# A written-out tail between attention and the second expert layer, and a first weight split shared by two engines

## The chip, the cores and the metric

The kernel runs on one core of a Trainium2 chip. The metric is device time in microseconds; of several runs the median counts. One run was taken with a profile, from which all rows below come.

## What is computed

Three blocks follow each other on 4096 tokens of 256 values: a mixture-of-experts layer, an attention over 1024 learned keys and values, and the same mixture-of-experts layer again with the same weights.

```python
x = L0_attn_inputs                                       # (8, 512, 256)
x = x + 0.5 * ffn(layernorm(x), Wg, W_in, W_out)
x = x + attn(layernorm(x), key_tokens, value_tokens)
x = x + 0.5 * ffn(layernorm(x), Wg, W_in, W_out)

# attn
g = gelu(x @ key_tokens.T)                               # (tokens, 1024)
out = g / norm(g) * sqrt(1024) @ value_tokens

# ffn: 8 experts, the best 2 of each token, 1280 places in an expert
probs = softmax(x @ Wg); top_vals, top_idx = top_k(probs, 2)
loc = place of each (token, choice) within its expert, first choices first
gates = top_vals where loc < 1280, normed to sum 1
hid = gelu(a) * g, where a, g = split(x_of_expert @ W_in)
y = sum of gates * (hid @ W_out), back in the order of tokens
```

## The kernel before

There is a program for each engine: SyncE (SP, the stores and plain loads), GpSimd (POOL), TensorE (PE), ScalarE (ACT) and VectorE (DVE). Each is an instruction list in an order fixed by hand, and semaphores tie them. Where a list waits, all that stands behind it on that engine waits too.

The tokens are handled in eight chunks of 512 (`CH` = 8), each as four tiles of 128. A number r from 0 to 15 counts the chunks that go through routing: 0 to 7 in the first expert layer, 8 to 15 in the second.

Routing a chunk is a strand over several engines. ACT norms the chunk (`norm_b`, L748) with scale and shift that GpSimd raises to a power (`power_b`, L325 and L332). TensorE transposes it in two halves into a PSUM bank (`xn_transposes`, L525). ACT copies both halves out (`xnT_copy`, L743). TensorE makes the logits (`router_logits`, L533). VectorE picks the best two experts and a running count (`route_choose`, L905 to L923). TensorE sums the count over partitions (`place`, L541 and L542). VectorE turns that into places and one-hot marks (`route_place` and `mark`, L962 to L941), of which ACT scales one part (`code_partitions`, L782). TensorE multiplies the marks (`marks`, L553), and VectorE adds the product to a table (`add_table`, L955). When the table of the last chunk is in, `route_rows` (L977 on) works out the row numbers `rows_in` (L987) by which GpSimd gathers tokens, and `gates` (L1006 on) the weights of both choices.

Attention runs 64 steps n, eight per chunk (`ATT_STEPS` = 64): `scores` (L676), gelu on ACT (L848), a high part on ACT (L852), a low part on VectorE (L1169), `values` (L687) three steps later (`ALAG` = 3), and a square on ACT (L861) that GpSimd adds to a sum of squares (L502). One chunk later TensorE sums these over partitions (`sum_squares`, L696), VectorE scales them (L1179), GpSimd takes a power (`power_norm`), VectorE adds the attention output to x (`add_attention`, L1151) and takes new statistics. Routing of chunk 8 + c - 2 lies in the steps of chunk c. All of this hangs on step numbers c and st in one loop per engine; so that the last chunks finish, the loops run on to c = CH + 2 with empty attention steps. The order of the work after the last attention step is then that of these step numbers.

The weights of an expert (1.5 MB) are loaded by SyncE into `w_raw`; ACT writes the high part of each quarter (`weights_hi`, L775), and another engine the low part, counted by the semaphore `w_split`. For experts 1 to 7 that engine is VectorE (`split_weights`, L1032); for expert 0 of each layer it is GpSimd (`split`, L348), in the first layer in steps c = 4 to 7 of the routing loop, in the second behind the last attention step.

An expert layer begins with eight gathers of tokens (`load_slots`, L370, two for each of four blocks of 256 rows), then gathers of gates (L378), then per block a gather of old sums (L386) and a scatter of new ones (L395), all issued by GpSimd. SyncE's list there is: store the gates (`store_gates`, L258), wait for `w_split`, load expert 1's weights (L243, L244), wait until four blocks of gathers have landed (L265), store the gates a second time, into the last two columns of `normed_tokens` (`add_gates`, L266). GpSimd waits for that last store before the gathers of the fifth block and the sums. VectorE's list is `route_rows`, `gates`, `experts`.

## Time and profile before

| | us |
|---|---|
| median of three runs | 1141.9 (1139.19 to 1143.58) |
| the profiled execution | 1137.53 |
| its span, first to last instruction | 1135.4 |
| TensorE busy | 1025.4 (90% of the span) |
| VectorE busy | 783.2 (69%) |
| GpSimd busy | 673.5 (59%) |
| ACT busy | 412.2 (36%) |

The page also gives the span in forty slices of 28.4 us, with the busy share of each engine in tenths:

```profile
## 2 busy tenths in 40 slices
PE   3766999899999999779999999559999999999996
...
DVE  3996767677677777545566665667687776777764
ACT  3632222222223232156777776322232232232221
POOL 4425766677677676435444444346767776776774
PEclk9956999999999999979999999669999999999999
```

The first three slices are the opening with the first routing; then comes the first expert layer, from about 475 us attention, from about 712 us the stretch in which the last two chunks are routed, and from about 750 us the second expert layer. Below, a row of a timeline is: start, duration, engine, line and operation, what is written from what with its shape, how many were merged into the row, and in brackets the idle time of that engine before it with what ended it.

### The profile page before, as it was taken

Reading aid. Unit: us, or ns where it says so; the run is one execution under the profiler, and the core shown is the slowest. Engines: PE = TensorE matmul, PEld = TensorE weight load, DVE = VectorE, ACT = ScalarE, POOL = GpSimd, SP = SyncE. Lnnn points to the kernel's source line nnn. Section 1 sums busy time; section 2 is a strip of 40 time slices with the busy share of each in tenths; the row PEclk is TensorE's granted clock in tenths of the full one; section 3 lists DMA queues with packets and bytes.
Section 4 is the critical chain, followed back from the end, with each engine's and each line's share of the span. In section 5 each row is a group of like instructions: output and inputs, shape, how many; then the busy total and the mean of one; then the engine's idle time right before and its main releaser. Section 6 shows DMA issues by size and latency. Waiting matters only on the chain. (4 is left out here: it accounts for less than half of the span.)

```text
span 1135.4 us, 22477 instructions
## 1 busy us (share of the span) xinstructions
PE 1025.4 (90%) x7922; PEld 992.7 (87%) x7922; DVE 783.2 (69%) x2350; ACT 412.2 (36%) x826; POOL 673.5 (59%) x698
## 2 busy tenths in 40 slices
PE   3766999899999999779999999559999999999996
PEld 3755999899999999668989899449999999999996
DVE  3996767677677777545566665667687776777764
ACT  3632222222223232156777776322232232232221
POOL 4425766677677676435444444346767776776774
PEclk9956999999999999979999999669999999999999
DMA  9524244242432422250111111132442333423220
GB/s 357 157 63 96 74 135 118 82 124 74 128 122 78 130 75 84 61 191 20 38 39 38 39 38 39 57 95 58 139 133 70 101 89 133 138 62 101 71 70 22
DMA packets 68605, 106.09 MB, mean 93 GB/s; under 512 B 20894, under 2 KB 51618, under 8 KB 68464
## 3 DMA queue, kind: packets, MB, share of 16 engines
q0 software_dynamic: 23680, 56.62, 17.6%
q1 hardware_dynamic: 44848, 48.44, 13.3%
q8 instruction: 48, 0.79, 0.3%
q14 instruction: 29, 0.24, 0.1%
HBM read 81.98 MB, written 37.95 MB: 106 GB/s over the span
## 5 line engine op out<-in xcount | busy, mean ns | idle before, releaser
L587 PE MATMUL bank<-xT,w_hl 128*128 128x256 f32 x3840 | 521.8, 286 | 5.3 <-DVE xT L1024 2.8
L587 PEld LDWEIGHTS bank<-xT,w_hl 128*128 128x128 f32 x3840 | 485.4, 193 | 6.2 <-DVE xT L1024 3.6
L793 ACT ACTIVATE act<-bank 128x256 f32<-128x256 f32 x320 | 122.6, 383 | 541.5 <-PE bank L587 541.5
L600 PE MATMUL bank<-w_hl,m_ring 128*128 128x256 f32 x1920 | 283.8, 284 | 12.1 <-DVE m_ring L1057 10.6
L600 PEld LDWEIGHTS bank<-w_hl,m_ring 128*128 128x128 f32 x1920 | 253.1, 192 | 14.9 <-DVE m_ring L1057 13.1
L1053 DVE TENSOR_TENSOR act<-act,bank 128x256 f32<-128x256 f32 x320 | 133.9, 418 | 131.1 <-ACT act L793 130.0
L370 POOL DMA_INDIRECT slots<-normed_tokens,cur_in x160 | 161.7, 1011 | 72.0 <-issue 34.8
L1057 DVE TENSOR_TENSOR m_ring<-act,m_ring 128x256 fp32r<-128x256 f32 x320 | 137.2, 429 | 10.9
L502 POOL TENSOR_TENSOR sqsum<-sqsum,sq 128x512 f32<-128x512 f32 x56 | 72.6, 1296 | 110.2 <-ACT sq L861 110.1
L386 POOL DMA_INDIRECT slots<-out_x,cur_out x80 | 85.2, 1066 | 45.2 <-issue 23.0
L386 POOL DMA_INDIRECT slots<-token_sums,cur_out x80 | 85.2, 1065 | 44.4 <-issue 23.0
L1055 DVE CAST m_ring<-act 128x256 fp32r<-128x256 f32 x320 | 103.2, 323 | 11.0
L395 POOL DMA_INDIRECT token_sums<-slots,cur_out x80 | 86.2, 1078 | 36.4 <-issue 23.2
L1169 DVE TENSOR_TENSOR w_hl<-act,w_hl 128x512 fp32r<-128x512 f32 x64 | 48.7, 761 | 84.4 <-ACT w_hl L852 84.4
L687 PEld LDWEIGHTS bank<-val,w_hl 128*128 128x128 f32 x768 | 100.3, 191 | 5.0
L676 PE MATMUL bank<-w_hl,keyT 128*128 128x512 f32 x384 | 103.8, 408 | 0.7 <-ACT w_hl L836 0.7
L1072 DVE SCALAR_TENSOR_TENSOR slots<-bank,slot_gate,slots 128x256 f32<-128x256 f32 x160 | 69.6, 476 | 49.2 <-DMA slots<-out_x,cur_out 13.3
L395 POOL DMA_INDIRECT out_x<-slots,cur_out x80 | 83.7, 1047 | 33.0 <-issue 22.9
L687 PE MATMUL bank<-val,w_hl 128*128 128x256 f32 x768 | 101.9, 283 | 0.0
L676 PEld LDWEIGHTS bank<-w_hl,keyT 128*128 128x128 f32 x384 | 70.1, 195 | 13.3 <-ACT w_hl L836 1.1
L325 POOL TENSOR_TENSOR rstd<-var,neg_half 128x4 f32<-128x4 f32 x32 | 33.3, 1041 | 59.5 <-DVE var L899 52.8
L569 PE MATMUL bank<-ident,slots 128*128 128x128 f32 x320 | 49.8, 280 | 14.2 <-DMA slots<-normed_tokens,cur_in 7.6
(135 smaller groups left out, 992.6 us busy)
## 6 DMA issues: line engine op xcount, KB each, us to landing
w_raw<-in_L_ffn_W_in SPq DMA_DIRECT2D x16, 1024.0 KB
normed_tokens<-xn SPq DMA_DIRECT2D x16, 516.0 KB, 3.9
w_raw<-in_L_ffn_W_out SPq DMA_DIRECT2D x16, 512.0 KB
x<-in_L_attn_inputs SPq DMA_DIRECT2D x8, 512.0 KB, 7.4
out_x<-x SPq DMA_DIRECT2D x8, 512.0 KB, 2.9
x<-token_sums SPq DMA_DIRECT2D x7, 512.0 KB, 7.4
slots<-normed_tokens,cur_in POOLq DMA_INDIRECT x160
slots<-token_sums,cur_out POOLq DMA_INDIRECT x80
```

The source lines that it names most:

```text
L370: nc.gpsimd.indirect_dma_start(out=slot_in[q % IN_BUFS][:, s, :], out_offset=None, in_=xnorm, in_offset=bass.IndirectOffsetOnAxis(ap=cur_i ...
L386: nc.gpsimd.indirect_dma_start(out=sum_rows[q % 2][:, s, :], out_offset=None, in_=sums[layer], in_offset=bass.IndirectOffsetOnAxis(ap=cur_ ...
L395: nc.gpsimd.indirect_dma_start(out=sums[layer], out_offset=bass.IndirectOffsetOnAxis(ap=cur_out[:, q // CPE, n:n + 1], axis=0), in_=sum_ro ...
L502: nc.gpsimd.tensor_tensor(sqsum[:, c % 2, :], sqsum[:, c % 2, :], sq[:, n % 2, :], ALU.add).then_inc(sq_added, 1)
L587: mm = nc.tensor.matmul(bank[s % 4][:, half * SW:(half + 1) * SW], w_in_hl[:, (q // CPE) % 2, a, kt, f0:f0 + P], xT[:, q % 2, c, kt, 0:SW] ...
L600: mm = nc.tensor.matmul(bank[4 + q % 2][:, sl * D:(sl + 1) * D], m_ring[:, s % 4, a, sl * P:(sl + 1) * P], w_out_hl[:, q // CPE, c, ft, :] ...
L676: mm = nc.tensor.matmul(bank[n % 2][:], keyT[:, a, kt, st * P:(st + 1) * P], aT[:, c % 2, b, kt, :], start=(m == 0 and kt == 0), stop=(m = ...
L687: mm = nc.tensor.matmul(bank[2 + 2 * (c % 2) + t // 2][:, (t % 2) * D:(t % 2 + 1) * D], ring[:, n % RING, a, t * P:(t + 1) * P], val[:, b, ...
L793: nc.scalar.activation(m_act[:, s % 4, :], bank[s % 4][:, 0:SW], ACT.Gelu).then_inc(gelu_done, 1)
L1053: nc.vector.tensor_tensor(h, h, bank[s % 4][:, SW:2 * SW], ALU.mult).then_inc(hid_done, 1)
L1055: nc.vector.tensor_copy(m_ring[:, s % 4, HI, :], h).then_inc(hid_hi, 1)
L1057: nc.vector.tensor_tensor(m_ring[:, s % 4, LO, :], h, m_ring[:, s % 4, HI, :].bitcast(F32), ALU.subtract).then_inc(hid_ready, 1)
```

## The change

Two edits. First, the loops of all five engines end with the last attention step (c up to CH - 1), and what came behind is written out as a list on each engine. On TensorE the last three `values` stand directly behind each other, then the sum of squares of chunk 7, the routing of chunk 14 and that of chunk 15. The second half of the transposes goes to a bank of its own (bank 2), so do the sums of squares (bank 3), the marks (bank 0) and the places (bank 1). On ACT two quarters of expert 0's weights come first, then the norm of chunk 14, its copies, two more quarters, then chunk 15. Second, GpSimd splits only quarters 0 and 1 of expert 0 in each layer; VectorE splits quarters 2 and 3 in a new function `split_first`, placed between `route_rows` and `gates`.

```diff
+        def xnT_bank(r, kt):
+            return bank[2] if r >= 2 * CH - 2 and kt == 1 else TP
+        def sumsq_bank(c):
+            return bank[3] if c == CH - 1 else RT
...
 # GpSimd, first layer
-                    split(0, 0, c - 4)
+                    if c < 6:
+                        split(0, 0, c - 4)
...
 # GpSimd, behind attention
-            for c in range(CH + 3):
+            for c in range(CH):
...
-                    if st == 1 and c == CH + 1:
-                        for m in range(PIECES):
-                            split(0, E, m)
...
+            split(0, E, 0)
+            power_norm(CH - 1)
+            split(0, E, 1)
+            power_b(2 * CH - 1)
             experts(1)
...
 # TensorE
+            for n in range(ATT_STEPS - ALAG, ATT_STEPS):
+                values(n)
+            pe.wait_ge(att_added, CH - 1)
+            sum_squares(CH - 1)
+            xn_transposes(2 * CH - 2, 0, tp_free)
+            xn_transposes(2 * CH - 2, 1, (att_added, CH - 1))
+            pe.wait_ge(agelu_done, ATT_STEPS)
+            marks(2 * CH - 3, bank[0])
+            pe.wait_ge(msq_ready, CH)
+            router_logits(2 * CH - 2)
+            place(2 * CH - 2, bank[1])
+            xn_transposes(2 * CH - 1, 0, (xnT_ready, KT * (2 * CH - 2) + 1))
+            xn_transposes(2 * CH - 1, 1, (xnT_ready, KT * (2 * CH - 2) + 2))
+            router_logits(2 * CH - 1)
+            pe.wait_ge(table_added, 2 * CH - 2)
+            marks(2 * CH - 2, bank[0])
+            pe.wait_ge(marks_ready, 2 * CH - 1)
+            place(2 * CH - 1, bank[1])
+            totals(1, bank[3])
+            pe.wait_ge(table_added, 2 * CH - 1)
+            marks(2 * CH - 1, bank[0])
...
 # ACT
-                    if st == 3 and c == CH:
-                        act_e.wait_ge(scores_done, ATT_STEPS)
-                        act_e.wait_ge(w_loaded, 32 * (E + 1))
-                        for m in range(PIECES):
-                            weights_hi(0, m)
...
+            act_e.wait_ge(w_loaded, 32 * (E + 1))
+            for m in range(2):
+                weights_hi(0, m)
+            norm_b(2 * CH - 2)
+            code_partitions(2 * CH - 3)
+            for kt in range(KT):
+                xnT_copy(2 * CH - 2, kt)
+            for m in range(2, PIECES):
+                weights_hi(0, m)
+            norm_b(2 * CH - 1)
+            code_partitions(2 * CH - 2)
+            for kt in range(KT):
+                xnT_copy(2 * CH - 1, kt)
+            code_partitions(2 * CH - 1)
...
 # VectorE
+            def split_first(layer):
+                for m in range(2, PIECES):
+                    cols = slice(m * WP, (m + 1) * WP)
+                    dve.wait_ge(w_hi, layer * E * PIECES + (m + 1))
+                    nc.vector.tensor_tensor(w_hl[:, 0, LO, cols], w_raw[:, cols], w_hl[:, 0, HI, cols].bitcast(F32),
+                                            ALU.subtract).then_inc(w_split, 1)
...
             route_rows(0, RT, bank[4])
+            split_first(0)
             gates(0)
...
-            for c in range(CH + 2):
+            for c in range(CH):
...
+            mean_square(CH - 1)
+            add_table(2 * CH - 3, bank[0])
+            attention_norm(CH - 1)
+            route_choose(2 * CH - 2)
+            route_place(2 * CH - 2, bank[1])
+            add_table(2 * CH - 2, bank[0])
+            route_choose(2 * CH - 1)
+            route_place(2 * CH - 1, bank[1])
+            route_rows(1, bank[3], bank[0])
+            split_first(1)
             gates(1)
```

`mean_square` and `attention_norm` hold what the loop's steps 3 and 4 held before (the scaling at L1179; the sum at L1151 and the statistics behind it).

## Rows read from the trace of the kernel before

**Rows 1.** Timeline (start us, us, engine line operation): TensorE between attention and second layer
```profile
706.49 4.47 PE L687 MATMUL bank<-val,w_hl 128*128 128x256 f32 x36
...
712.30 1.33 PE L553 MATMUL bank<-slots 128*128 128x160 bf16 x8 [0.90 <-DVE slots L941]
...
715.34 0.95 PE L696 MATMUL bank<-ones_col,sqsum 128*128 128x1 f32 x8
...
728.42 1.09 PE L525 MATMUL bank<-ident,xn 128*128 128x128 f32 x4
...
735.27 3.56 PE L533 MATMUL bank<-wg,xnT 128*128 128x8 f32 x16 [0.77 <-ACT xnT L743]
```

**Rows 2.** Timeline of VectorE, same stretch and start of second layer
```profile
713.66 0.49 DVE L955 TENSOR_TENSOR table<-table,bank 128x320 f32<-128x320 f32 x1 [1.42 <-PE bank L553]
...
717.62 1.66 DVE L1151 SCALAR_TENSOR_TENSOR x<-bank,rstd,x 128x256 f32<-128x256 f32 x4 [1.13 <-POOL rstd L325]
...
721.31 0.18 DVE L905 COPY logits<-bank 128x32 f32<-128x32 f32 x1
...
722.90 1.68 DVE L918 COPY onehot<-prefix 128x16 bf16<-128x16 bf16 x1
...
738.86 0.19 DVE L905 COPY logits<-bank 128x32 f32<-128x32 f32 x1 [4.69 <-PE bank L533]
...
740.86 0.33 DVE L923 TENSOR_TENSOR_SCAN prefix<-carry_mask,onehot 128x80 bf16<-128x80 bf16 x1
...
754.43 0.69 DVE L1024 TENSOR_TENSOR xT<-bank,xT 128x512 fp32r<-128x512 f32 x1 [0.96 <-ACT xT L788]
```

**Rows 3.** Timeline of ACT, same stretch
```profile
716.02 3.03 ACT L775 CAST w_hl<-w_raw 128x768 fp32r<-128x768 f32 x4
722.80 2.08 ACT L748 ACTIVATE xn<-x,shift,rstd 128x256 f32<-128x256 f32 x4 [3.76 <-POOL shift L332]
...
734.54 0.58 ACT L743 COPY xnT<-bank 128x512 f32<-128x512 f32 x1 [1.95 <-PE bank L525]
743.70 0.83 ACT L782 ACTIVATE slots<-slots,pcol 128x640 bf16<-128x640 bf16 x1 [8.57 <-DVE slots L936]
```

**Rows 4.** Timeline of GpSimd, same stretch: the four splits
```profile
722.72 7.14 POOL L348 TENSOR_TENSOR w_hl<-w_raw,w_hl 128x768 fp32r<-128x768 f32 x4
```

**Rows 5.** Chain of waits, start of second layer: start us, us, what
```profile
757.31 6.04 DMA slots<-normed_tokens,cur_in
...
763.44 7.51 DMA normed_tokens<-half_gate
...
776.18 2.83 DMA slots<-out_x,cur_out
```

**Rows 6.** Timeline of TensorE, first chunks of either layer, with idle before
```profile
149.56 0.97 PE L600 MATMUL bank<-w_hl,m_ring 128*128 128x256 f32 x6 [2.57 <-DVE m_ring L1057]
...
781.08 0.98 PE L600 MATMUL bank<-w_hl,m_ring 128*128 128x256 f32 x6 [1.08 <-DVE m_ring L1057]
```

**Rows 7.** Timeline of VectorE, opening stage, beside GpSimd's splits
```profile
77.06 0.84 DVE L967 TENSOR_SCALAR full<-loc 128x8 f32<-128x8 f32 x1
...
82.09 0.67 DVE L913 COPY top<-top 128x8 f32<-128x8 f32 x1
```

**Rows 8.** Timeline of GpSimd and VectorE, second layer, one split and its neighbours
```profile
786.85 1.02 POOL L386 DMA_INDIRECT slots<-out_x,cur_out  x1 [0.30 <-issue]
...
787.98 0.95 DVE L1032 TENSOR_TENSOR w_hl<-w_raw,w_hl 128x768 fp32r<-128x768 f32 x1
...
788.17 1.64 POOL L386 DMA_INDIRECT slots<-out_x,cur_out  x1 [0.31 <-issue]
```

**Rows 9.** SyncE's DMA issues, first layer, then second
```profile
96.36 0.43 SPq L243 DMA_DIRECT2D w_raw<-in_L_ffn_W_in  x1
...
106.11 0.37 SPq L266 DMA_DIRECT2D normed_tokens<-half_gate  x1
...
753.87 0.43 SPq L243 DMA_DIRECT2D w_raw<-in_L_ffn_W_in  x1
```

More of the change, by code:

```diff
@@ L494, in _ @@
             power_a(1)
-            for c in range(CH + 3):
+            for c in range(CH):
                 for st in range(ST):
                     n = c * ST + st
-                    if st >= 1 and n < ATT_STEPS:
+                    if st >= 1:
                         pool.wait_ge(sq_done, n + 1)
@@ L702, in _ @@
             tp_free = (axT_ready, KT)
-            for c in range(CH + 3):
+            for c in range(CH):
                 for st in range(ST):
                     n = c * ST + st
-                    if n < ATT_STEPS:
-                        scores(n)
-                    if 0 <= n - ALAG < ATT_STEPS:
+                    scores(n)
+                    if n >= ALAG:
                         values(n - ALAG)
-                    if st in (1, 2) and 2 <= c < CH + 2:
+                    if st in (1, 2) and c >= 2:
                         xn_transposes(CH + c - 2, st - 1, tp_free)
@@ L714, in _ @@
                         marks(CH + c - 3, RT)
-                    if st == 2 and 1 <= c <= CH:
+                    if st == 2 and c >= 1:
                         if c >= 3:
@@ L718, in _ @@
                         sum_squares(c - 1)
[L719 to L723 removed]
+                    if st == 4 and c >= 2:
+                        pe.wait_ge(msq_ready, c)
                         router_logits(CH + c - 2)
@@ L742, in xnT_copy @@
                     act_e.wait_ge(logits_done, r - 1 if r < CH else r)
-                nc.scalar.copy(xnT_of(r)[:, kt, :], TP[:]).then_inc(xnT_ready, 1)
+                nc.scalar.copy(xnT_of(r)[:, kt, :], xnT_bank(r, kt)[:]).then_inc(xnT_ready, 1)
             def norm_apply(kind, chunk, slot, ready, tiles=range(CT)):
@@ L840, in _ @@
                 lna_hi(0, kt)
-            for c in range(CH + 3):
+            for c in range(CH):
                 for st in range(ST):
@@ L861, in _ @@
                             nc.scalar.activation(sq[:, n % 2, :], act[:, n % ACTS, :], ACT.Square).then_inc(sq_done, 1)
-                    if st == 0 and 2 <= c < CH + 2:
+                    if st == 0 and c >= 2:
                         norm_b(CH + c - 2)
@@ L865, in _ @@
                         code_partitions(CH + c - 3)
-                    if st in (1, 2) and 2 <= c < CH + 2:
+                    if st in (1, 2) and c >= 2:
                         xnT_copy(CH + c - 2, st - 1)
@@ L1161, in _, with mean_square, attention_norm @@
                 lna_lo(0, kt)
-            for c in range(CH + 2):
+            def mean_square(c):
+                dve.wait_ge(sumsq_done, c + 1)
+                nc.vector.tensor_scalar(var[:, 3, :], sumsq_bank(c)[:, 128:128 + CT], 1.0 / S, None, ALU.mult).then_inc(msq_ready, 1)
+            def attention_norm(c):
+                dve.wait_ge(norm_ready, c + 1)
+                dve.wait_ge(av_done, ST * (c + 1))
+                for t in range(CT):
+                    ins = add_attention(c, t)
+                ins.then_inc(att_added, 1)
+                dve.wait_ge(att_added, c + 1)
+                for t in range(CT):
+                    ins = norm_stats(1 + c % 2, CT * c + t)
+                link(ins)
+                norm_var(1 + c % 2, varb_ready)
+            for c in range(CH):
                 stats_steps = {0: 0, 2: 1, 3: 2, 6: 3} if c else {2: 0, 3: 1, 4: 2, 6: 3}
@@ L1176, in _ @@
                         add_table(CH + c - 3, RT)
-                    if st == 3 and 1 <= c <= CH:
-                        dve.wait_ge(sumsq_done, c)
-                        nc.vector.tensor_scalar(var[:, 3, :], RT[:, 128:128 + CT], 1.0 / S, None, ALU.mult).then_inc(msq_ready, 1)
-                    if st == 4 and 1 <= c <= CH:
-                        dve.wait_ge(norm_ready, c)
-                        dve.wait_ge(av_done, ST * c)
-                        for t in range(CT):
-                            ins = add_attention(c - 1, t)
-                        ins.then_inc(att_added, 1)
-                        dve.wait_ge(att_added, c)
-                        for t in range(CT):
-                            ins = norm_stats(1 + (c - 1) % 2, CT * (c - 1) + t)
-                        link(ins)
-                        norm_var(1 + (c - 1) % 2, varb_ready)
+                    if st == 3 and c >= 1:
+                        mean_square(c - 1)
+                    if st == 4 and c >= 1:
+                        attention_norm(c - 1)
                     if st in (5, 6) and c + 1 < CH:
                         lna_lo(c + 1, st - 5)
-                    if st == 5 and 2 <= c < CH + 2:
+                    if st == 5 and c >= 2:
                         route_choose(CH + c - 2)
```

22 lines of the change are left out of this document (7 added, 15 removed).

## The prediction

> **What bounds the kernel now.** I read the page's slices first: TensorE is busy nearly everywhere except in the opening stage and in one hole about 40 us wide between attention and the second expert layer. Only those two places matter for this change. The timelines of the hole, engine by engine [rows 1 to 4], show one strand passed round: VectorE picks experts for a chunk (L905 to L923), TensorE counts (L541), VectorE places (L962 to L941), TensorE makes the table (L553), VectorE adds it. Chunks 14 and 15 (the last two of attention's eight) go through it one behind the other, and GpSimd can issue the first gather only when the last table stands. The reader should see three things there. VectorE's choice for chunk 15 starts at 738.86, 17.6 us after that for chunk 14 at 721.31 [rows 2]. TensorE's logits for chunk 15 are late because transposes, an ACT copy and marks stand in turn before them [rows 1, 3]. And at 722.72 GpSimd starts four splits of weights, 7.14 us in all [rows 4]; right behind, VectorE's small copy at 722.90 takes 1.68 us, where the larger one at 738.86 takes 0.19: it ends as the first split ends. The whole choice for chunk 14 lasts from 721.31 to TensorE's next work at 728.42, about 7 us, where that for 15 lasts 2.33 [rows 1, 2, 4].
>
> Then the chain of waits: behind the hole it runs not through TensorE but through GpSimd's last gather (6.04 us to landing), the store of the gates into normed_tokens (7.51 us), and the gather of the old sums, up to TensorE's idle 1.08 us at 781.08 [rows 5, 6]. So in the first 30 us of the expert layer, what counts is when the gates' store lands.
>
> **Tail, step by step, on the clock of the trace before.** 36 matmuls of values take 4.47 us from 706.49; the change puts the last 12 right behind them, so they end at 712.4, and the sums of squares (0.95) at 713.3 [rows 1]. GpSimd's first split now starts behind its last sum of squares, while VectorE places chunk 13; one VectorE operation waits for it, a quarter of 7.14 or 1.8 us at most, and none at least. VectorE's marks, which TensorE had at 712.30, are then there at 714.1 [rows 1, 4]. That hides: TensorE has two sets of transposes behind its 713.3, which fill most of the time to then. Of ACT's four weight copies (3.03 us) two now stand ahead of the norm of chunk 14, which TensorE needs only behind 713.3, and two where ACT waits for shift values until 721 [rows 3]; both hide. Without that cover each pair would cost 1.5, the split 1.8. Marks 1.33 and table 0.49 from 714.1: the attention sum starts at 715.9 in place of 717.62 [rows 1, 2]. From there to the choice for chunk 14 it took 717.62 to 721.31, 3.7 us: 719.6. The second split of GpSimd (715.2 to 717.0) lies beside operations that read PSUM. The choice takes 738.86 to 741.19 where nothing blocks it, 2.33 us: 721.9 [rows 2].
>
> Next comes chunk 15's way to its logits. ACT's norm started 1.5 us behind the choice's start and takes 2.08: 723.2; transposes 1.09 and about 0.9: 725.2 [rows 1, 3]. ACT's order puts the code of chunk 14 ahead of the copies; it needs VectorE's first marks, which released ACT 2.5 us after the choice (741.19 to 743.70): 724.4, and 0.83 more: 725.2 [rows 2, 3]. Both meet. Two copies of 0.58, overlapping: 726.3. Logits 3.56: 729.9; marks of 14, 1.33: 731.1; VectorE, which now has the table of 14 ahead of the choice for 15 and waits idle for it from 725.4 on, adds it in 0.4: 731.5 [rows 1 to 3]. So the choice for chunk 15 starts at 731.5 instead of 738.86: **7.4 us earlier**. Behind it come the same instructions as before as far as the first gather. My ends for this are 6.4 and 8.0: the lower if the 10.4 us from TensorE's transposes behind choice 14 (728.42) to 738.86 do not shrink [rows 1, 2] (by the steps above they become 9.5), the higher if ACT copies without that wait.
>
> **First layer.** GpSimd splits two pieces instead of four. The two that go had stretched two small VectorE operations, of under 0.2 us each elsewhere, to 0.84 and 0.67 us [rows 2, 7], and VectorE has no idle time between them and the last marks, so the first gather comes **1.2 us earlier**.
>
> **What VectorE's splits cost.** The same form takes 0.95 us in the loop [rows 8]; two make 1.9 us in each layer. They stand behind the rows for the gather, so the first gather is not behind them; but the gates are, and behind the gates SyncE's store of the gates and the load of expert 1's weights, which in program order stand ahead of the second store. In the second layer VectorE had 0.96 us to spare at 754.43 [rows 2], so TensorE's first matmul is up to 0.9 late; the idle 1.08 at 781.08 takes that up [rows 6]. What isn't taken up is the chain through the gates' store, which SyncE issues when the last of eight gathers has landed. In the first layer it came 106.11 - 96.36 = 9.75 us behind the issue of the weights, in the second 763.44 - 753.87 = 9.57 [rows 5, 9]: nearly a fixed distance, as if gathers could not finish before the 1.5 MB of weights beside them. The weights go out 1.9 us later. The trace shows no run with them elsewhere, so I bound it. At worst all 1.9 passes on, with up to 0.5 more because a GpSimd issue beside a VectorE split took 1.64 us where the one before it took 1.02 [rows 8]: 2.4. At best nothing passes on; a gain is capped at 0.3 by TensorE's own path (1.08 less 0.9). I take **1.4 us** in each layer, nearer the upper end, since two layers agree on the distance, but with less of the gathers left behind the weights. In the first layer it costs the same: TensorE's wait of 2.57 us at 149.56 shows it hanging on old sums there too [rows 6].
>
> Here the Trainium skill speaks against the change. Its page "SBUF — State Buffer" (section "SBUF: two separate sides") says VectorE and GpSimd share one port pair as an exclusive lock for a whole instruction, and that GpSimd cannot write the descriptors of its own DMAs while a VectorE operation that needs two ports holds it. The four splits and the 1.68 us copy agree with a lock [rows 2, 4]; the issue of 1.64 us shows a delay of 0.62, not the 0.95 of a whole split [rows 8]. [...]
>
> **Sum.** -7.4 - 1.2 + 1.4 + 1.4 = -5.8 us. The profiled execution took 1137.5 (span 1135.4, so 2.1 outside it) and would take 1131.7; it lies 4.4 under the median of the runs shown, 1141.9. The same difference on the median gives 1136.1; I give 1136.
>
> **Rivals.** (a) *The gathers do not wait for the weights.* Then nothing passes on, and it is -7.4 - 1.2 = -8.6: 1133.3. For it: weights that start 1.9 us later are out of the way of one more gather, and the gather of sums, with no weights beside it, lands in 2.83 us instead of 6.04 [rows 5]. Against it: the fixed distance above. The Trainium skill's page "DMA: Bandwidth & Descriptors" (section "Queues, rings and completion order") says that each DMA engine takes its queues in turn, a packet at a time, which would give this case; the 9.57 and 9.75 us do not look like it [rows 5, 9]. (b) *The start of the layer gives more back*: 2.4 per layer: -8.6 + 4.8 = -3.8, 1138.1. For it: rows 8 and the long queue of GpSimd behind the gates' store; against it, the gate gathers, which GpSimd has to issue meanwhile anyway. (c) *Slower.* The gates' store collides with the delayed weights. A gather beside weights took 6.04 instead of 2.83, about double [rows 5]; the store, doubled, costs 7.5 to 8.5 us more in a layer where the weights cover all of it. It decides once the two layers together lose 8.6, that is when half of each store is covered; full cover of one layer's on top of my sum gives 1144.6. Against it: SyncE issues the store only when the gathers are in, and these came about when the weights ended, so a shift of 1.9 covers 2 of 7.5 us at most. (d) *The order does not do what it says*: VectorE, held by the table of 14 in program order, still waits for TensorE about as long as in the trace before, and only the lock's delay and the earlier sum of squares are won. That is the lower end of the tail's bounds: -6.4 - 1.2 + 2.8 = -4.8, 1137.1.
>
> **How the numbers follow.** Forecast 0.50, (a) 0.20, (b) 0.15, (d) 0.10, (c) 0.05. The forecast's own range is 1134.5 to 1138. With the other cases and a scatter of medians of about 2 us, I leave out a tenth at either end: 1131.5 to 1140.5. 0.5% is 5.7 us, about what a measurement of this kernel can tell from no change, and my sum lies right on it. Faster by over 0.5%: a little over half of the forecast, nearly all of (a), a part of (d): 0.52. Within 0.5%: the rest of these and (b): 0.42. Slower, (c) and scatter: 0.06.
>
> **What would show it.** The step from VectorE's choice 14 to choice 15 falls from 17.6 to about 12 us; no VectorE copy of 1.68 us stands behind choice 14; the last table comes 7 to 8 us sooner after attention's last value; VectorE has two splits of 0.95 us between its row numbers and the gates; the store of the gates is issued 9.5 us after the weights in both layers (if sooner, (a)); and the wait in front of the first sums is as long as before. The forecast is wrong if VectorE or ACT meets new waits in the tail, if the store lands more than 9 us after its issue (c), or if attention itself changes, of which I see no cause.

## The result, and the profile after

The changed kernel took 1130.83 us (median of 6 runs, 1129.84 to 1133.53), the kernel before 1138.79 beside it (6 runs, the three shown and three more at 1137.8 to 1138.4): ratio 0.9932, 95% interval 0.9904 to 0.9959. In a later batch it was 1131.87 against 1137.8, ratio 0.9936 (0.9912 to 0.9960). The profiled execution took 1129.84, its span 1128.1; before, 1137.53 and 1135.4. 1136.0 was forecast with a range down to 1131.5. The time lies 0.7 below the range.

The page of the changed kernel: busy time by engine, and the slices of TensorE.

```profile
PE 1027.7 (91%) x7922; PEld 995.8 (88%) x7922; DVE 780.9 (69%) x2354; ACT 412.5 (37%) x826; POOL 662.8 (59%) x694
...
PE   3766999999999999779999999569999999999996
```

GpSimd is busy 10.7 us less, VectorE 2.3 us less although it took over four splits: most of the small operations that GpSimd's splits had held are short again. The hole of TensorE is still there, with 5 and 6 where it had 5 and 5.

The timeline of the changed kernel between attention and the second layer, TensorE, VectorE and GpSimd (the rows that answer to [rows 1, 2, 4]; this trace runs 3.83 us ahead of the other at attention's last gelu, so 3.83 is to be added for a comparison):

```profile
702.65 5.91 PE L697 MATMUL bank<-val,w_hl 128*128 128x256 f32 x48
708.40 0.95 PE L706 MATMUL bank<-ones_col,sqsum 128*128 128x1 f32 x8
...
722.24 3.58 PE L543 MATMUL bank<-wg,xnT 128*128 128x8 f32 x16 [1.09 <-ACT xnT L768]
```

```profile
706.15 1.71 DVE L1003 SCALAR_TENSOR_TENSOR full<-choice,full 128x8 f32<-128x8 f32 x1
...
711.88 1.65 DVE L1193 SCALAR_TENSOR_TENSOR x<-bank,rstd,x 128x256 f32<-128x256 f32 x4
...
715.57 0.18 DVE L938 COPY logits<-bank 128x32 f32<-128x32 f32 x1
...
717.15 0.19 DVE L951 COPY onehot<-prefix 128x16 bf16<-128x16 bf16 x1
...
727.04 0.49 DVE L988 TENSOR_TENSOR table<-table,bank 128x320 f32<-128x320 f32 x1 [5.68 <-PE bank L563]
727.45 0.18 DVE L938 COPY logits<-bank 128x32 f32<-128x32 f32 x1
...
739.53 1.82 DVE L1044 TENSOR_TENSOR w_hl<-w_raw,w_hl 128x768 fp32r<-128x768 f32 x2
```

```profile
705.97 1.87 POOL L356 TENSOR_TENSOR w_hl<-w_raw,w_hl 128x768 fp32r<-128x768 f32 x1
```

The reader should see four things. The choice for chunk 15 (727.45) starts 11.9 us behind that for chunk 14 (715.57), where it was 17.6. The copy that took 1.68 us takes 0.19 (717.15). One such delay is left, at another small operation, 1.71 us at 706.15 beside the split of 705.97, while TensorE still has attention's values to do. And VectorE is idle for 5.68 us ahead of the table of chunk 14, the one long wait that is left there.

Where the 7.35 us between the two spans lie (from the same instructions in both traces; "row numbers" are the values, written at L1020 now, that let GpSimd issue the first gather of a layer):

| stage | before | after | difference |
|---|---|---|---|
| start to the first layer's row numbers | 90.14 | 89.23 | -0.91 |
| from there to the start of attention's first gelu | 403.35 | 401.20 | -2.15 |
| from there to attention's last gelu | 213.20 | 212.43 | -0.77 |
| from there to the second layer's row numbers (the tail) | 40.92 | 33.43 | -7.49 |
| second layer, to TensorE's last matmul | 378.77 | 382.75 | +3.98 |

The tail alone is larger than the whole gain, and the second layer gave 4 us back. The experiments had to tell how much of that the change causes. Beside the spans, the time outside them fell too, from 2.1 us to 1.7. It is so in every run: about 1.7 where VectorE splits two quarters, about 2.1 where it splits none, in the new order too. Why, no run shows.

### The profile page after: what moved, and what is told of

The parts are those of the page before. It is cut to its first block, busy times and chain, and to the rows that moved or that the text cites. A ratio compares the mean times of both kernels' runs of the same rounds, so it can differ in the third digit from the quotient of the medians.

```text
span 1128.1 us, 22478 instructions
## 1 busy us (share of the span) xinstructions
PE 1027.7 (91%) x7922; PEld 995.8 (88%) x7922; DVE 780.9 (69%) x2354; ACT 412.5 (37%) x826; POOL 662.8 (59%) x694
## 4 chain that ended last, share of the span: by engine, by line
PE 71%; DVE 6%; issue 5%; DMA 4%; POOL 3%; ACT 1%; POOLq 0%; SPq 0%; DVEq 0%
PE bank L597 34%; PE bank L610 17%; PE bank L686 7%; PE bank L697 6%; PE bank L579 3%; PE bank L543 1%; POOL token_sums L403 1%; DMA slots<-token_sums,cur_out 1%; PE bank L563 1%; DMA token_sums<-slots,cur_out 1%; POOL slots L394 1%; DVE slots L1113 1%; DMA normed_tokens<-half_gate 1%; POOL slots L378 1%; PE bank L671 1%
## 5 line engine op out<-in xcount | busy, mean ns | idle before, releaser
L610 PEld LDWEIGHTS bank<-w_hl,m_ring 128*128 128x128 f32 x1920 | 254.0, 193 | 13.1 <-DVE m_ring L1098 11.6
L1098 DVE TENSOR_TENSOR m_ring<-act,m_ring 128x256 fp32r<-128x256 f32 x320 | 137.2, 429 | 10.9
L579 PE MATMUL bank<-ident,slots 128*128 128x128 f32 x320 | 50.3, 282 | 13.8 <-DMA slots<-normed_tokens,cur_in 7.2
```

Source lines behind the costliest of these rows:

```text
L579: mm = nc.tensor.transpose(TP[:, kt * SW + s * P:kt * SW + (s + 1) * P], slot_in[q % IN_BUFS][:, s, kt * P:(kt + 1) * P], ident[:])
L610: mm = nc.tensor.matmul(bank[4 + q % 2][:, sl * D:(sl + 1) * D], m_ring[:, s % 4, a, sl * P:(sl + 1) * P], w_out_hl[:, q // CPE, c, ft, :] ...
L1098: nc.vector.tensor_tensor(m_ring[:, s % 4, LO, :], h, m_ring[:, s % 4, HI, :].bitcast(F32), ALU.subtract).then_inc(hid_ready, 1)
```

## The experiments

**The two halves of the change, each alone.** The new order with all four splits left to GpSimd (in the first layer as before, in the tail behind its last power):

```diff
-            split_first(0)
...
-            split_first(1)
...
             power_b(2 * CH - 1)
+            split(0, E, 2)
+            split(0, E, 3)
```

> The tail as in the changed kernel, but GpSimd splits all four quarters of expert 0 in both layers and VectorE none; in the second layer GpSimd's third and fourth split stand behind the power for chunk 15. Compared with the changed kernel. Theory (the delay of VectorE by GpSimd's splits is on the path): these two splits run from about 717 to 720.5, beside the end of VectorE's choice for chunk 14 and the placing behind it; one VectorE operation waits for each, so the choice for chunk 15 comes 2 to 3.4 us later, and the first layer's row numbers 1.2 later; VectorE's 1.9 us of splits ahead of the gates are gone in both layers. In all 2 to 4.5 us longer than the changed kernel. Rival (VectorE has 5.7 us of idle time before the table of chunk 14, which takes the delay up): the choice for chunk 15 comes at the same distance from attention's end, within 0.5 us, and the time is the changed kernel's plus 1 at most.

Measured: 1132.89 us, ratio 0.9936 (0.9912 to 0.9959). The tail takes 36.55 us, 3.12 more than the changed kernel's, as the theory had it. The time lies 2.1 us above the changed kernel's, but the two intervals overlap. The other half is the old order with VectorE's two splits (against the kernel before, first layer left out):

```diff
                     if st == 1 and c == CH + 1:
-                        for m in range(PIECES):
+                        for m in range(2):
                             split(0, E, m)
...
             route_rows(1, bank[0], RT)
+            split_first(1)
             gates(1)
```

> The kernel before with its old order behind attention; only the second edit is made: GpSimd splits two quarters of expert 0 and VectorE two, between row numbers and gates, in both layers. Compared with the kernel before: the first layer's row numbers 1.2 us sooner; in the second layer the last two of GpSimd's four splits no longer hold VectorE, 1.5 + 0.5 = 2 us sooner. Theory P, that of the prediction (the later load of expert 1's weights delays the second store of the gates, 1.4 us per layer): 3.2 - 2.8 = 0.4 us shorter. Theory N (the delay is not passed on): 2.5 to 3.2 us shorter, and the second store is issued 16 to 16.6 us behind the row numbers in both layers, where it was 15.8 to 16.0.

Measured: 1137.19 us, ratio 0.9983 (0.9965 to 1.0002), which is 4.0 us faster to 0.2 slower: neither theory is decided by the time. The tail takes 38.85 us. So the order by itself is worth 4.37 us of the tail (40.92 to 36.55), VectorE's splits by themselves 2.07, and both together 7.49: in the new order the two splits that are gone from GpSimd are worth 3.12. Where they come from stands in the timeline of VectorE and GpSimd in the new order with four splits:

```profile
722.35 1.68 DVE L952 COPY onehot<-prefix 128x16 bf16<-128x16 bf16 x1
723.92 1.89 DVE L954 TENSOR_TENSOR onehot<-choice,iota_e 128x32 bf16<-128x32 f32 x2
```

```profile
722.16 3.60 POOL L356 TENSOR_TENSOR w_hl<-w_raw,w_hl 128x768 fp32r<-128x768 f32 x2
```

Inside the choice for chunk 14 two small steps, 0.19 and 0.29 us in the changed kernel, take 1.68 and 1.89 beside GpSimd's last two splits: 3.1 us, as much as the tail is longer, so all of it is on the path.

**Does the second store of the gates hang on the load of expert 1's weights?** The load was moved, once behind that store and once ahead of the gates' first store:

```diff
             def experts(layer):
                 sp.wait_ge(w_split, PIECES * (layer * E + 1))
-                load_weights(1)
                 add_gates(layer)
+                load_weights(1)
```

> The changed kernel, with SyncE's load of expert 1's weights put behind the second store of the gates, in both layers, so that no weights are on their way while the first eight gathers land. Theory P (the landing hangs on the weights): the last gather lands 2.8 to 3.2 us after its issue in place of 6.1 to 6.3, so the second store is issued about 13.3 us behind the row numbers in place of 16.5. Theory N (it hangs on the gathers themselves): 16 to 16.5 as before. What it does to the time is open in both: the store of the gates and the gathers of gates then meet the weights, and expert 1's weights arrive 4 to 6 us later than in the changed kernel, which ACT needs some 22 us behind the row numbers; up to 3 us longer per layer if it waits for them, up to 3 us shorter if not.

```diff
                 load_weights(1)
+                store_gates(layer)
                 add_gates(layer)
...
-            store_gates(0)
...
-            store_gates(1)
```

> The changed kernel, with SyncE's load of expert 1's weights put ahead of the first store of the gates, in both layers: it then waits for VectorE's two splits alone and leaves about 2.6 us sooner. Theory P (the gathers finish a fixed 9.6 us behind the weights' issue): the second store of the gates, issued 16.5 us behind the row numbers in the changed kernel, comes 1.4 to 2.6 us sooner, and the time falls by 2.5 to 5 us. Theory N (the gathers take about 6 us from the last issue to landing whatever the weights do): the second store stays within 0.5 us of 16.5, and the time within 1 us. A third outcome, if weights and gathers share the DMA engines and the weights now meet more of the gathers: store up to 1 us later.

Measured: late 1136.39 us, ratio 0.9993 (0.9971 to 1.0015); early 1131.68 us, ratio 0.9931 (0.9907 to 0.9954). SyncE's issues in the second layer, first of the changed kernel, then with the load early (row numbers at 739.87), then with it late (row numbers at 744.08), and under it two lines of the late one's chain of waits:

```profile
744.29 0.43 SPq L251 DMA_DIRECT2D w_raw<-in_L_ffn_W_in  x1
...
752.75 0.37 SPq L274 DMA_DIRECT2D normed_tokens<-half_gate  x1
```

```profile
744.98 0.37 SPq L251 DMA_DIRECT2D w_raw<-in_L_ffn_W_in  x1
...
754.51 0.37 SPq L275 DMA_DIRECT2D normed_tokens<-half_gate  x1
```

```profile
757.18 0.36 SPq L274 DMA_DIRECT2D normed_tokens<-half_gate  x1
757.59 2.12 SPq L251 DMA_DIRECT2D w_raw<-in_L_ffn_W_in  x1
```

```profile
754.36 2.73 DMA slots<-normed_tokens,cur_in
...
759.75 11.72 DMA w_raw<-in_L_ffn_W_out
```

By distance from the row numbers: with no weights beside the gathers the store goes out after 13.1 us (757.18 - 744.08), with the weights issued at 5.1 after 14.6 (754.51 - 739.87; 13.8 and 13.9 in two later profiles), at 6.3, as in the kernel before, after 15.5, at 8.0 after 16.4 (these two are means of five profiles, given below). The gathers do wait for the weights, and the later the weights, the later the store. The last gather then lands in 2.73 us, where it took 6.04 beside the weights [rows 5]. But a load that waits for the store is too late for its expert: it is on the chain with 11.72 us, and TensorE then stands for 4.25 us at 770.

The time did not follow the store. With the weights early it goes out about 2 us sooner in either layer, and 2.5 to 5 us were expected; the time, 1131.68, is the changed kernel's (1130.83 and, later, 1131.87). Two things are seen in the traces. The store gives about half of it back: from its issue to GpSimd's next gather it takes 9.2 to 10.4 us in the three profiles with early weights (two of them come below), where it takes 8.2 to 9.0 in the five with the weights at 8.0. And there is little to win behind it: at the first sums, some 34 us behind the row numbers, TensorE waits 0.47 us in the mean over these five profiles' ten layers, 1.16 at most, and not at all with early weights.

**The next wait of the tail.** VectorE's 5.68 us ahead of the table of chunk 14 come from TensorE doing the logits of chunk 15 first. Turned round:

```diff
-            router_logits(2 * CH - 1)
             pe.wait_ge(table_added, 2 * CH - 2)
             marks(2 * CH - 2, bank[0])
+            router_logits(2 * CH - 1)
```

> The changed kernel with one line of TensorE's tail moved: the marks of chunk 14 stand ahead of the logits for chunk 15. Theory (the step of the prediction: VectorE is held in program order by the table of 14, 1.6 us behind the logits): marks run as soon as VectorE has made them, the logits start about 0.5 us later, the table is added in VectorE's idle time, and the choice for chunk 15 starts 1.0 to 1.3 us sooner: from attention's last gelu to the second layer's row numbers 32.2 to 32.5 us in place of 33.4. Rival (the logits are what VectorE waits for, the table rides along): 33.4 within 0.2.

Measured: 1129.75 us, ratio 0.9926 (0.9898 to 0.9953). The tail takes 32.12 us, 1.31 less than the changed kernel's, as the theory had it. The time can't be told apart from the changed kernel's.

**A stall inside the layers.** VectorE's split for the experts behind the first, one step of its loop later, so that the weights behind it are loaded later too:

```diff
-                    if ft == 0 and q % CPE and not (last and q >= CPE):
+                    if ft == (1 if q % CPE == CPE - 1 else 0) and q % CPE and not (last and q >= CPE):
```

> The changed kernel with VectorE's last split of each further expert one TensorE step later (behind ft 1 instead of ft 0 of the expert's last block), so that SyncE's load of the next expert's weights leaves about 2.2 us later. Theory G (TensorE's stalls of 1.6 to 2.6 us at the ends of experts come from a gather of sums that lands beside that load, and TensorE's clock falls behind some of them): the stalls at about 146, 794 and 981 us shrink below 1 us each, the clock's falls in the second layer go with them, and the time falls by 4 to 9 us below the changed kernel. Rival (the stalls hang on GpSimd's scatters, which must land before the next expert's gather of sums): stalls and time as in the changed kernel, within 1 us. The stall of 2 us near 197, at the loop's first turn, where nothing that the profile shows is waited for, stays in both.

The three together (weights early, marks first, split later):

> The changed kernel with three edits together: expert 1's weights ahead of the first store of the gates, the marks of chunk 14 ahead of the logits for chunk 15, and the last split of each further expert one step later. If the steps add up: second store of the gates 14.6 us behind the row numbers in both layers (measured with the first edit alone), 32.2 to 32.5 us from attention's last gelu to the row numbers, stalls at the experts' ends below 1 us: 6 to 12 us below the changed kernel. If the stalls hang on the scatters: 2 to 3 us below it.

Measured: split later 1135.71 us, ratio 0.9969 (0.9947 to 0.9990); the three together 1132.13 us, ratio 0.9949 (0.9926 to 0.9973), with a tail of 32.14 us. The later split does what it was meant for: in the changed kernel TensorE stands 1.84 and 1.81 us at 58 us behind the row numbers of the two layers and 2.00 at 245 in the second, and none of these is over 0.6 with the later split (one of 2.00 has come at 206 in the second layer, none with the three together). But 4 to 9 us were expected of it, 6 to 12 of the three together, and the time is no gain; it looks like a loss. What the stalls gave back is lost in the first layer: up to attention's first gelu it takes 406.69 and 411.05 us from the row numbers, in two profiles of the changed kernel 401.20 and 404.79, while the second takes 380.01 and 373.22 to TensorE's last matmul in place of 382.75 and 381.44. Busy time by stretch where TensorE's loop over pairs of experts jumps back for the first time, changed kernel first, then the later split (stretch, us, then busy PE, PEld, DVE, ACT, POOL with counts, granted clock, DMA share, GB/s):

```profile
189.00:192.00 3.00, 3.00 (x27) 3.00 (x26) 2.34 (x7) 0.65 (x2) 1.96 (x2) 1.00 0.99 384
192.00:195.00 3.00, 3.00 (x28) 3.00 (x27) 2.00 (x7) 0.38 (x1) 0.65 (x1) 1.00 0.91 194
195.00:198.00 3.00, 1.47 (x13) 1.27 (x11) 1.72 (x4) 0.86 (x2) 2.39 (x3) 1.00 0.35 94
```

```profile
192.00:195.00 3.00, 3.00 (x28) 3.00 (x27) 1.56 (x6) 0.50 (x2) 0.57 (x1) 1.00 1.05 400
195.00:198.00 3.00, 0.56 (x5) 0.36 (x3) 1.74 (x4) 0.74 (x2) 2.08 (x3) 0.94 0.78 125
198.00:201.00 3.00, 1.42 (x7) 1.45 (x7) 0.88 (x2) 0.00 (x0) 2.39 (x3) 0.50 0.34 109
```

The load of weights (384 to 400 GB/s) has moved 3 us later, up against the jump, and TensorE's idle time there is 4.02 us instead of 2.04 (3.93 with the three together). At the second jump it stands 3.51 and 5.27 us for issue, the changed kernel in neither profile. That the load causes the longer stalls was not tested apart.

**Without the later split:** weights early and marks first alone.

> The changed kernel with both small moves that the stages said were gains: the gates' first store behind the load of expert 1's weights (so the weights go out 5.1 us behind the row numbers in place of 8.0), and the marks of chunk 14 ahead of the logits of chunk 15. By the stages: 1.3 us less in the tail (32.1) and 1.8 to 2.7 us less up to the second store's issue in each layer, of which at most 1.2 per layer reaches the first sums. So 1.3 + 0 to 2.4 = 1.3 to 3.7 us under the changed kernel, 1127 to 1129.5, if the code fetches fall alike in both; the rival: the scatter of those fetches is as large, and the two medians can't be told apart (ratio to the kernel before 0.992 to 0.994 as with each move alone).

Measured: 1128.78 us, ratio 0.9927 (0.9899 to 0.9955), the changed kernel beside it in the same batch 1131.87. The tail takes 32.14 us, and the second store goes out 14.5 and 13.9 us behind the row numbers. Its ratio is among the two lowest of all, and 1.3 to 3.7 us under the changed kernel were expected, but six runs between 1124.6 and 1134.4 don't set it apart from that kernel.

**What of all this is scatter?** The three kernels again, unchanged:

> The changed kernel itself, a second profile of it. What is asked is where the scatter of several microseconds comes from. In the profiles so far TensorE stands for 1.5 to 5 us with no releaser at the places where its loop over pairs of experts jumps back, and packets of the queue named instruction land there; the profiles of the changed kernel and of the kernel before hold 48 packets on that queue, those of four of the seven experiments 57, with nine more behind the second jump of the first layer. Theory 1 (the packets belong to the run): the count here may be 57, the stalls and the falls of the granted clock to 0.5 sit elsewhere than at 795 and 983 us, and the span differs from 1128.1 by some us. Theory 2 (they belong to the program): 48 packets again, falls at the same two places, span within 1 us of 1128.1. By both the time from attention's last gelu to the second layer's row numbers is 33.4 us within 0.3.

> The tail in its new order with GpSimd's four splits as before, a second profile. Its first profile held 57 code packets, a stall of 2.1 us at 292.4 and falls of the granted clock at 200 and 296 us. If these belong to the program, they come again; if to the run, the count is 48 or the falls sit elsewhere. Tail 36.5 us within 0.3 by both.

> The kernel before, a second profile. Its first one held 48 code packets and no fall of the granted clock inside an expert layer. If that is the program's, the span is 1135.4 within 1 us and there is no fall; if it is the run's, falls of 3.4 us appear in a layer and each costs about 1.7 us. Tail 40.9 us within 0.3 by both; the second store of the gates issued 15.8 to 16.0 us behind the row numbers in each layer.

> The kernel before, timed against itself, and a third profile of it. Both profiles so far hold no fall of the granted clock inside an expert layer, where the other eleven profiles, of kernels changed in one place or another, hold one to four of 3.4 us at half clock. Theory 1 (falls come with the changed order of work): none here either, and the change gives back 1.7 us for each fall. Theory 2 (falls are scatter behind code fetches and late landings): one or more here. The ratio to itself is 1 within its interval; what the median strays from that of the same batch is the scatter that a difference of medians of six runs carries, about 1 us by the five medians so far (1137.2 to 1139.5).

Measured: the changed kernel 1131.87 us (span 1131.2), the new order with GpSimd's splits 1131.65 (one run, span 1129.6), the kernel before 1136.05 (one run, span 1134.0), and the kernel before against itself 1139.72 beside 1138.83, ratio 1.0009 (0.9990 to 1.0028; span 1136.6). The tail comes out alike each time: 40.92, 40.95 and 40.91 before; 33.43 and 33.44 after; 36.55 and 36.55 with the order alone. The layers don't. The same program, the new order with GpSimd's splits, at the second jump of TensorE's loop: packets of the queue that the page names instruction, TensorE's timeline and one stretch, first profile, then second.

```profile
q8 instruction: 57, 0.93, 0.3%
```

```profile
291.53 0.88 PE L611 MATMUL bank<-w_hl,m_ring 128*128 128x256 f32 x6
294.55 2.04 PE L598 MATMUL bank<-xT,w_hl 128*128 128x256 f32 x12 [2.14 <-issue]
```

```profile
296.00:298.00 2.00, 1.23 (x6) 1.14 (x6) 1.77 (x5) 0.38 (x1) 1.70 (x2) 0.50 0.35 125
```

```profile
q8 instruction: 48, 0.79, 0.3%
```

```profile
293.61 0.88 PE L611 MATMUL bank<-w_hl,m_ring 128*128 128x256 f32 x6
294.33 1.60 PE L598 MATMUL bank<-xT,w_hl 128*128 128x256 f32 x12
```

```profile
296.00:298.00 2.00, 2.00 (x19) 2.00 (x18) 1.59 (x6) 0.35 (x1) 1.51 (x2) 1.00 0.29 107
```

Nine more packets of 16 KB came from the jump on in one execution, TensorE waiting 2.14 us for nothing but issue, and not in the other. Over all fourteen profiles the two go together: the five with 57 packets, of five kernels, have a stall of 2.1 to 5.3 us for issue at this jump, the nine with 48 have none. So the packets belong to the run and not to the program, and so do the places of the falls of the granted clock: at 795 and 983 us in the first profile of the changed kernel, at 199, 292 and 800 in the second; none in two profiles of the kernel before, at 199 and 991 in its third. The theory that the falls come with the new order is gone: with it and GpSimd's four splits neither profile has one in the second layer. VectorE's splits are another matter. Of the five profiles with GpSimd's four splits one has a fall in the second layer; of the five with VectorE's two and the weights at 8.0 each has one or two.

## Why the prediction missed

The step that failed is the last one of the sum, "The same difference on the median gives 1136.1". The difference itself, -5.8, lies inside what was measured: by the interval of the ratio it is -4.7 to -10.9 us. On 1138.8, the median of the six runs beside the changed kernel, it gives 1133.0, inside the range. The terms one by one:

**The tail, predicted -7.4: right, step by step.** Put on the clock of before (plus 3.83), the sums of squares start at 712.2 (forecast: behind the values' end at 712.4), the attention sum at 715.7 (715.9), the choice for 14 at 719.4 (719.6), the logits of 15 at 726.1 (726.3) and the choice for 15 at 731.3 (731.5). The tail as a whole is 7.49 shorter, in two profiles, by the order and the splits together. Rival (d), an order that doesn't do what it says, is out: its tail was 6.4 shorter at most.

**First layer, predicted -1.2: right.** The two small operations that had taken 0.84 and 0.67 us [rows 7] now read:

```profile
77.33 0.17 DVE L1000 TENSOR_SCALAR full<-loc 128x8 f32<-128x8 f32 x1
...
81.69 0.17 DVE L946 COPY top<-top 128x8 f32<-128x8 f32 x1
```

The row numbers stand at 89.33 in the mean of five profiles with VectorE's splits (the changed kernel twice, the old order, marks first, split later) and at 90.52 in five with GpSimd's four (the kernel before three times, the new order twice): 1.19.

**"I take 1.4 us in each layer": the mechanism is right, the size is off at the store and open at the layer's end.** As the moved loads show, weights 1.8 us later bring a later store. The means of the same five and five profiles, in us from the row numbers of a layer (the last six rows are starts of TensorE's matmuls on xT, 1920 in a layer, 240 for an expert):

| | GpSimd splits four | VectorE splits two | difference |
|---|---|---|---|
| store's issue, first layer | 15.85 | 16.86 | +1.0 |
| store's issue, second layer | 15.53 | 16.38 | +0.85 |
| first gather behind the store's landing, first layer | 24.40 | 25.47 | +1.1 |
| the same, second layer | 23.94 | 24.81 | +0.9 |
| 1st matmul, first layer | 8.57 | 8.26 | -0.3 |
| 1st matmul, second layer | 7.58 | 8.25 | +0.7 |
| 240th matmul, first layer | 54.21 | 54.72 | +0.5 |
| 240th matmul, second layer | 53.26 | 54.10 | +0.8 |
| 1920th matmul, first layer | 381.2 | 382.4 | +1.2 |
| 1920th matmul, second layer | 376.2 | 379.2 | +3.0 |

At the store 1.1 and 0.9 were passed on, 2.0 in place of 2.8, well inside the bounds of 0 to 2.4 each. The reason for 1.4 was that the distance from weights to store would stay near 9.6. It fell: in the changed kernel it is 8.6 (105.86 - 97.24) and 8.5 (752.75 - 744.29), and 1.75 us more ahead of the weights is time for one more gather's issue (one goes out each 1.25 us), which probably was through before they came. By the sign that the prediction set itself, a sooner store speaks for rival (a); but (a) said that nothing passes on, and two thirds of the 1.4 did. In the second layer much of what passes on is GpSimd's own: its last gather goes out 0.6 us later behind the row numbers.

TensorE is late by less in the first eighth of a layer, and not by way of the store alone. In the second layer VectorE makes the first xT behind its splits and the gates, before and after:

```profile
755.18 2.93 PE L587 MATMUL bank<-xT,w_hl 128*128 128x256 f32 x12 [1.40 <-DVE xT L1024]
```

```profile
744.54 2.93 PE L597 MATMUL bank<-xT,w_hl 128*128 128x256 f32 x12 [2.17 <-DVE xT L1065]
```

The prediction let the idle 1.08 us at 781.08 take that up, but this wait was the one execution's: of the ten layers in the five profiles with GpSimd's splits it is the only one ahead of the first sums. (The 2.57 at 149.56 is a later wait, at the change from the first expert to the second. And 1.08 less 0.9 caps a gain at 0.2, not 0.3; it enters nothing.)

By the end of the second layer the loss is 3.0, and there the two groups don't overlap: 375.7 to 376.7 us with GpSimd's splits, 377.3 to 381.4 with VectorE's. In the first layer they do (379.0 to 383.0, 379.7 to 384.7). Beside the store, TensorE's stall at 58 us in the second layer is longer in four of the five (1.81 to 2.88 us, against 1.20 to 1.66 in the other group; the later split has none), and in three of the four a fall of the granted clock follows. How the splits bring that about is not shown.

**"The same difference on the median gives 1136.1": the wrong base.** With the measured terms up to the store, and the 0.35 us outside the span that nobody forecast, the sum is -7.5 - 1.2 + 1.1 + 0.9 - 0.35 = -7.05; forecast was -5.8. With the layers as long as at their last matmuls (+1.2, +3.0) it is -4.85. The medians, 7.4 apart (below), lie nearer the first. On the profiled execution, 1137.5, the forecast gave 1131.7, within 0.9 of the first median; that is partly luck, as this execution lay 1.1 under the median that follows, and the difference was 1.6 short. It was put on 1141.9 instead, the median of three runs, and the text took the profiled one for low by 4.4. It was the three that were high: over the 72 runs of the kernel before in four later batches the median is 1138.6. The changed kernel's 12 runs have a median of 1131.2, 7.4 under that. Of the 5.2 us between 1136.0 and 1130.83, 3.3 are then the base (1141.9 - 1138.6), 1.6 the difference (7.4 - 5.8), and 0.3 is between the two medians and rounding. The base is the larger fault.

**What was not foreseen.** "If attention itself changes, of which I see no cause" was named as a way to be wrong; it did not change by more than 0.8 us. But the layers have a scatter of their own, and the sum was made as if they had none. Of the +3.98 us of the second layer in the first pair of profiles, about 3.4 are two falls of the granted clock to 0.5 (the lower of the two levels, 1.2 GHz in place of 2.4), beside a profile with none. Here is the first of them, TensorE's timeline and the stretches:

```profile
791.40 1.60 PE L597 MATMUL bank<-xT,w_hl 128*128 128x256 f32 x12
794.81 1.45 PE L610 MATMUL bank<-w_hl,m_ring 128*128 128x256 f32 x6 [1.81 <-DVE m_ring L1098]
```

```profile
793.00:795.00 2.00, 0.19 (x2) 0.19 (x2) 1.93 (x6) 0.38 (x1) 0.09 (x1) 1.00 0.46 121
795.00:797.00 2.00, 2.00 (x11) 2.00 (x11) 1.83 (x8) 0.00 (x0) 1.70 (x2) 0.52 0.16 37
```

TensorE was idle for 1.81 us, then came 3.4 us at half clock: 11 matmuls in 2 us instead of 19 to 20, by estimate about 1.7 us lost for each such fall, 3.4 for the two. What is left, 0.6, is near the 0.7 by which the layer's first matmul is late. The kernel before scatters in the same way: of its 72 runs, the 24 with a mean granted clock of 0.945 or 0.946 took 1140.2 us in the mean, the 11 with 0.951 took 1136.2. The profiled execution on which the sum was made had 0.951.

**The other rivals.** (b), more lost at the start of the layer (2.4 each), is out by the table for the start of both layers, and by the time: 1138.1 was its forecast. Over the whole second layer the profiles show a loss of that size. (c), the store collides with the weights: from its issue to the next gather it was 8.6 and 8.4 us in the means of the five with VectorE's splits against 8.5 and 8.4 with GpSimd's; nothing was doubled, though early weights made it longer, as shown above.

Of the Trainium skill's "SBUF — State Buffer", section "SBUF: two separate sides", the prediction took that it speaks against the change, as GpSimd's DMA issues might wait for VectorE's splits. What the section says of GpSimd's descriptors holds for VectorE's operations in a two-port mode. Of operations with two inputs in SBUF, as a split is, it says that they and a GpSimd operation that reads SBUF shut each other out. These are the two layers' issues beside the two splits (92.42 to 94.30 and 739.53 to 741.35):

```profile
93.31 0.94 POOL L378 DMA_INDIRECT slots<-normed_tokens,cur_in  x1 [0.30 <-issue]
```

```profile
739.79 1.52 POOL L378 DMA_INDIRECT slots<-normed_tokens,cur_in  x1 [0.30 <-issue]
```

The one took no longer than the next ones (0.94), the other 0.57 longer, ending as the splits end. All nine profiles of kernels with VectorE's splits show the same two times within 0.01 us. So an issue that began inside the first split took until the second had ended, and one that began with the second was not held; what makes the difference no run shows. Between GpSimd's and VectorE's arithmetic a lock agrees with the trace (1.71 us at 706.15, ending with the split at 707.8).

## What to carry to other kernels

A path that passes between engines can be walked instruction by instruction with the durations of the old trace, and comes out within a few tenths of a us; what lies off it needs an allowance for its own scatter. Put a difference on a median of many runs, and take the median of a few as uncertain by what single runs scatter: here three runs were 3.3 us off. Before a load is moved, ask what shares its stretch at the new place: earlier helped the gathers and slowed the store behind them, later starved its expert, and a few us later brought it up against a loop's jump.

## What the runs showed of the hardware

In the first layer TensorE stops where its hardware loop jumps back for the first time, in all fourteen profiles: for 2.0 to 3.0 us, for 3.9 to 4.0 with a load of weights just ahead of it, and waiting for nothing but issue while packets of the instruction queue land. At the second jump it stood 2.14 us in one execution of a program and didn't stop for code in the next, with 57 and 48 such packets. At the jumps of the second layer no profile shows a stall for issue, and in the changed kernel's first profile no packet of that queue lands between 834 and 1034 us. The Trainium skill's "Runtime: NRT & Kernel Launch" (section "Instruction fetch mechanics") says that a taken branch to code which is not held on the chip waits for a DMA of it; the stalls and the packets agree, and the pair of profiles shows that the same jump may or may not find it.

Gathers of rows beside 1.5 MB of weights came in later the later these weights were sent: the store behind them in the second layer at 13.1, 13.8 to 14.6, 15.5 and 16.4 us behind the row numbers, for no weights beside them and weights at 5.1, 6.3 and 8.0. What made the two distances shrink against each other, and why the falls of the granted clock follow some stalls and not others of the same length (1.81 us at 793 was followed by one, 2.57 at 147 [rows 6] was not), stays open.
